# Gathering 32 left-over columns on ScalarE instead of GpSimd, three blocks ahead, in a four-layer graph network

### What is the reference?

```python
# s = x[:, :64], v = x[:, 64:].reshape(N, 32, 3); node rows are 160 wide
sc  = concat([s @ W_s, einsum('nud,uv->nvd', v, W_v)])     # the linear map of the node row
agg = segment_sum(messages(f(x)[src], edge_attr, w(edge_scalars)), dst, N)
conv = lin(agg)
# layer 0: out = x + lin(agg / den)          layer 1: out = cos(a) * sc + sin(a) * conv
# layer 2: out = sc + alpha * conv           layer 3: pre = attr * (sc + conv); out = gated(pre)
x = layernorm(x + out)
```

### What was edited?

In layers 1 to 3 the copy of the 32 left-over columns into XR leaves GpSimd's loop for ScalarE's, where it stands after the copy out of PSUM and is made three blocks ahead instead of two. It waits for the load of the block's rows and for the transposes of two blocks before, as it did. The first three copies are interleaved with the first two copies out of PSUM. ScalarE's loop ends its rolled part earlier, so that the last five blocks are written out.

```diff
@@ GpSimd, node stage
-                def rest_rows(tr):
-                    b, q = tr.b, tr.m
-                    gp.wait_ge(S4["nldx"][q], node_dma(l, tr, PERX))
-                    gp.sem_inc(go, 1)
-                    if tr.has(-2, NTRIPS):
-                        gp.wait_ge(S["pe_ring"], cnt(ph, "pe_ring", tr.shift(-2)))
-                        gp.sem_inc(go, 1)
-                    gp.tensor_copy(XR[b][:, :].rearrange("p (t f) -> p t f", t=T), X[q][:, :, 0:32])\
-                      .then_inc(S["xr_done"], 1)
-                if l:
-                    rest_rows(Trip(0, 0))
-                    rest_rows(Trip(0, 1))
                 def node_trip(tr):
-                    if l and tr.has(2, NTRIPS):
-                        rest_rows(tr.shift(2))
@@ ScalarE, node stage
+                def rest_rows(tr):
+                    b, q = tr.b, tr.m
+                    ac.wait_ge(S4["nldx"][q], node_dma(l, tr, PERX))
+                    if tr.has(-2, NTRIPS):
+                        ac.wait_ge(S["pe_ring"], cnt(ph, "pe_ring", tr.shift(-2)))
+                    ac.copy(XR[b][:, :].rearrange("p (t f) -> p t f", t=T), X[q][:, :, 0:32])\
+                      .then_inc(S["xr_done"], 1)
-                for g in range(AHEAD[l]):
-                    rows_t(Trip(0, g))
+                if l:
+                    rest_rows(Trip(0, 0))
+                    rest_rows(Trip(0, 1))
+                rows_t(Trip(0, 0))
+                if l:
+                    rest_rows(Trip(0, 2))
+                rows_t(Trip(0, 1))
                 def node_trip(tr):
                     if tr.has(AHEAD[l], NTRIPS):
                         rows_t(tr.shift(AHEAD[l]))
+                    if l and tr.has(3, NTRIPS):
+                        rest_rows(tr.shift(3))
                     if l == 3 and tr.has(1, NTRIPS):
                         gates(tr.shift(1))
-                trips(ac, NTRIPS, node_trip, NBUF)
+                trips(ac, NTRIPS, node_trip, NBUF, NBUF - 1)
```

### Where does the old version spend its time?

One profiled execution on the slowest core, in us unless ns is written; L12 is line 12 of the kernel. 1 busy time (PEld: TensorE's weight loads), 2 busy tenths in 40 slices (PEclk: granted clock), 3 DMA queues, 4 the chain that ended last, 5 costly groups with the idle time before them and its releaser, 6 DMA issues.

```text
span 6237.0 us, 96593 instructions
## 1 busy us (share of the span) xinstructions
PE 4116.5 (66%) x19079; PEld 3169.3 (51%) x19079; DVE 4099.3 (66%) x12820; ACT 2446.3 (39%) x4998; POOL 4042.3 (65%) x4997
## 2 busy tenths in 40 slices
PE   2688888888566677755556877555589995333333
PEld 1466666666455444445554544455545554333333
DVE  2688888888699545468886455455556664555555
ACT  1233333333255433336664333366644442222223
POOL 2567777777244688867677888688877884444444
PEclk9778777787687788866557888766689997666666
DMA  6311111111388322235553222355522222333332
GB/s 198 100 34 36 36 34 36 35 35 36 99 233 234 100 53 53 53 104 165 160 164 85 54 55 55 100 178 178 180 61 61 62 62 79 101 101 104 105 101 91
DMA packets 760874, 594.35 MB, mean 95 GB/s; under 512 B 307759, under 2 KB 643135, under 8 KB 760720
## 3 DMA queue, kind: packets, MB, share of 16 engines
q1 hardware_dynamic: 603152, 449.29, 24.3%
q0 software_dynamic: 157568, 143.55, 9.7%
HBM read 361.87 MB, written 245.17 MB: 97 GB/s over the span
## 4 chain that ended last, share of the span: by engine, by line
DVE 24%; PE 23%; issue 20%; POOL 18%; DMA 6%; ACT 3%; SPq 3%; POOLq 1%; DVEq 0%; ACTq 0%
PE ps L1176 6%; POOL agg L822 5%; POOL nrs L876 3%; PE ps L1400 3%; DMA agg<-OUT,scid 3%; PE ps L1260 3%; POOL G L792 3%; PE ps L1286 2%; DVE nbs L1892 2%; DMA es_in<-in_edge_attr 2%; DVE angk L1825 2%; PE ps L1348 2%; SPq L680 1%; DVE R L1841 1%; PE ps L1290 1%
## 5 line engine op out<-in xcount | busy, mean ns | idle before, releaser
L822 POOL DMA_INDIRECT agg<-OUT,scid x800 | 1045.2, 1306 | 329.6 <-issue 253.0
L1176 PE MATMUL ps<-ident,X 128*128 128x128 f32 x1176 | 291.5, 396 | 1118.0 <-POOL XR L891 1058.4
L1561 DVE TENSOR_TENSOR PR<-ps,WT 128x500 f32<-128x500 f32 (+1 forms) x500 | 329.6, 676 | 713.1 <-PE ps L1348 689.8
L1176 PEld LDWEIGHTS ps<-ident,X 128*128 128x128 f32 x1176 | 191.8, 201 | 1158.5 <-issue 1158.5
L1400 PE MATMUL ps<-nwm,WT 128*128 128x128 f32 (+1 forms) x3136 | 709.1, 399 | 0.0
L1400 PEld LDWEIGHTS ps<-nwm,WT 128*128 128x128 f32 x3136 | 665.2, 299 | 2.3
L792 POOL DMA_INDIRECT G<-tab_a,gidx x400 | 516.7, 1292 | 140.6 <-issue 134.5
L1286 PE MATMUL ps<-rb,PR 128*125 128x193 f32 (+2 forms) x1600 | 539.0, 424 | 95.5 <-ACT O L1057 43.0
L1124 ACT COPY WT<-ps 128x640 f32<-128x640 f32 x392 | 271.3, 692 | 835.8 <-PE ps L1176 835.2
L792 POOL DMA_INDIRECT Y<-in_x,gidx x300 | 413.2, 1377 | 208.6 <-issue 208.3
L912 POOL TENSOR_TENSOR R<-R,X 128x768 f32<-128x768 f32 x98 | 145.2, 1482 | 505.9 <-DVE R L1841 505.9
(11 more groups left out here) (257 smaller groups left out, 11056.0 us busy)
## 6 DMA issues: line engine op xcount, KB each, us to landing
X<-tab_a SPq DMA_DIRECT2D x196, 322.0 KB, 3.7
agg<-zeros SPq DMA_DIRECT2D x24, 1568.0 KB, 19.1
AG<-agg SPq DMA_DIRECT2D x98, 384.0 KB, 3.0
tab_a<-Y SPq DMA_DIRECT2D x100, 322.0 KB, 4.1
AG<-agg SPq DMA_DIRECT2D x98, 328.0 KB, 4.1
AG<-agg SPq DMA_DIRECT2D x98, 324.0 KB, 3.3
AG<-agg SPq DMA_DIRECT2D x98, 322.0 KB, 3.3
X<-tab_b SPq DMA_DIRECT2D x98, 322.0 KB, 3.8
```

The lines of the kernel that those rows point to most:

```text
L822: gp.indirect_dma_start(agg[:, :], bass.IndirectOffsetOnAxis(ap=scid[b][:, j:j + 1], axis=0), OUT[b][:, j, :], None, bounds_check=AROWS - ...
L1176: return pe.transpose(dst, src, ident[0:parts, 0:parts])
L1561: ve.tensor_tensor(PR[c][0:w, :], psF[0:w, c, 0:EC], wT[tr.b][c][0:w, 0:EC], ALU.mult)\
```

### How fast was the old version?

| what | before |
|---|---|
| time, median of 3 | 6241.25 us |
| profiled execution, its own time | 6238.83 us |
| its span | 6237.0 us |
| mean granted TensorE clock | 0.764 |
| busy: PE, DVE, POOL, ACT | 66%, 66%, 65%, 39% |
| L1176 (transposes) waited for XR of L891 | 1058.4 us, 276 times |
| mean DMA rate | 95 GB/s |

### Faster or slower?

The edit saved 7.4% of the run time.

| | before | after |
|---|---|---|
| median of the runs | 6241.64 us (4 runs) | 5777.29 us (4 runs, 5772.55 to 5792.09) |
| ratio to before | | 0.9257, 95% interval 0.9232 to 0.9282 |
| profiled execution, its span | 6238.83 us, 6237.0 us | 5781.43 us, 5779.6 us |
| mean granted TensorE clock | 0.764 | 0.78 |

The account below looks back on a forecast made before the run. The prediction took a ring of waits to bound the last node stage, with no engine full, and VectorE to limit it once opened. Its terms: 6241 - 418 - 5 - 28 = 5790 us, range 5735 to 5885.

Parts of the forecast that it names:

- The ring of waits: Last node stage: no engine full, PE waits 6.5 us a block for GpSimd's XR copy; 10.17 us a block.
- VectorE becomes the limit of that stage: Last node stage: VectorE needs 5.74 us a block, 5.9 with small gaps; 98 x 4.27 = 418 us less.
- DMA traffic would go from 99 to about 171 GB/s: Last node stage: traffic rises to near the 164 GB/s that the node stage at 2736 us moves.
- The first of the three stages: Node stage at 2736 us: VectorE is 89% busy, so it gains next to nothing, 5 us.
- In the middle stage GpSimd, 78% busy with chained small steps, sets the pace: Stage at 3850 us: GpSimd loses a 0.29 us copy per block, 28 us less.
- ScalarE, idle for 46%, has room for it: Stage at 3850 us: what ScalarE adds, some 0.3 us a block, fits in its idle 46%.
- The way to the other side: Ring merely closes through in-order ScalarE; each of 294 blocks pays 0.3 us more: 6330 us; slower given 0.03.

### Why the prediction came out, and where its terms missed

The main cause of the 464 us is the lead of one block in the last node stage. Before, TensorE's transposes of block g+2 waited for a copy that GpSimd came to only after the inverse norms of the block before (in program order it opens GpSimd's next turn), the products of block g+1 stood behind those transposes in TensorE's queue, and VectorE, GpSimd and again the copy waited for the products: a ring of 10.13 us a block in which no engine was more than 53% busy. With the copy made for block g+3, TensorE still waits for it, 2.1 instead of 6.5 us a block, but the products now end 1.2 us before VectorE comes free for them. Both halves of the change were run alone:

| 97 blocks of N3 | two blocks ahead | three blocks ahead |
|---|---|---|
| GpSimd copies | 982.7 us | 552.8 us |
| ScalarE copies | 902.9 us | 553.1 us |

On either engine the lead opens the ring, to within 0.3 us of the same length; on ScalarE without it 350 us of the 430 are lost again, and the kernel took 6137 us in its single run. On GpSimd with it the kernel took 5794 us. The kernel before took 6234 us on that chip.

Point by point:

- *The ring of waits, and that a turn of lead opens it*: held, shown by the table.
- *VectorE becomes the limit of that stage, 5.74 us of its work a block, 5.9 with gaps*: held in kind, a little long in size. The stage took 5.70 us a block, and between two additions in its middle lie 5.62 us. VectorE is 92% busy in it. With the statistics there taken over half the columns, 0.35 us less of VectorE's work a block, it shortened by 32.5 us. The term was 418 us; it measured 429.6.
- *DMA traffic would go from 99 to about 171 GB/s without becoming a limit*: held; it measured 174 GB/s at 54% of the DMA engines.
- *The first of the three stages, with VectorE 89% busy, gains 5 us*: it gained 2.1 us. GpSimd was freed of its 0.29 us copy there and waited longer for ScalarE's sines instead. In the middle of the stage, from 2850 to 3250 us, that wait rose by 13.2 us over 66 blocks, 0.20 us each (total, times, longest; before, then after):

```profile
POOL co L929 <- ACT sc L1132: 75.7, 66, 1.7
...
POOL co L917 <- ACT sc L1125: 88.9, 66, 1.9
```

- *In the middle stage GpSimd, 78% busy with chained small steps, sets the pace, so its copy comes off in full, 28 us; ScalarE, idle for 46%, has room for it*: the limit held, the size and both shares did not. The 78% and the 46% came from a stretch that begins 140 us before that stage; inside it GpSimd was 82% busy, ScalarE idle for 36%, and GpSimd's waits there were the 0.2 us between one dependent step and the next. The stage gained 22.3 us. The copy lasts 0.29 us, but GpSimd's next step starts before its recorded end, 0.24 us after its start in this block (start us, duration us, work):

```profile
4201.42 0.29 POOL L891 COPY XR<-X 128x128 f32<-128x128 f32 x1
4201.66 0.20 POOL L934 TENSOR_TENSOR co<-co,X 128x4 f32<-128x4 f32 x1
```

  On average over 86 blocks it was 0.25 us, so the term is about 24 us, not 28. Nor is the gain only the copy's removal from GpSimd: the lead alone, with GpSimd still copying, gave 7.3 us, and the other engine alone, without the lead, 18.9 us. Together the halves gave less than the sum of the two.
- *The way to the other side, a ring closed through ScalarE*: that ring exists as soon as the lead is taken away, but even then the kernel is not slower than before (6137 against 6234 us on that chip).

The predicted 5790 us was 13 us above the measured 5777 us. The terms made 451 us; the two spans differ by 457.4 us, with 11.6 us more than forecast from the last stage, 8.6 us less from the other two and 3.4 us from outside the three. That the total came out so close is in part luck, as the misses of the stages have opposite signs. The medians differ by another 7 us, as the two profiled executions are not the median ones.

What VectorE's 5.62 us are made of is worth a look. Its product of a 128x384 tile in the last stage (L1885) takes 1.83 us, a sum of the same size (L1889) 0.67 us. The start of the stage, in the kernel in which GpSimd copies three blocks ahead, shows what makes the difference; there GpSimd's big product (L912) happened to meet another instruction of VectorE:

```profile
5228.12 1.48 POOL L912 TENSOR_TENSOR R<-R,X 128x768 f32<-128x768 f32 x1 [0.29 <-DVE R L1842]
5228.25 1.62 DVE L1884 TENSOR_TENSOR R<-R,SGN 128x256 f32<-128x256 f32 x1 [0.31 <-ACT SGN L1146]
...
5229.80 0.64 DVE L1886 TENSOR_TENSOR R<-R,SGN 128x384 f32<-128x384 f32 x1
```

The 128x256 product, 0.41 us elsewhere, took 1.62 us and ended 0.27 us after GpSimd's, and the 128x384 product, for once after it, took 0.64 us. So, by an estimate from these durations (1.83 less 0.64 us), about 1.2 us of each block of VectorE's new limit is time behind GpSimd's product. The Trainium skill, SBUF — State Buffer, sections "Who interferes with whom" and "Summary: rules for kernel authors", states that a VectorE instruction with two SBUF inputs contends with a GpSimd instruction that reads SBUF, and that the one that issues second blocks until the first finishes; this trace agrees, apart from the 0.14 us by which the blocked product ended sooner than the full 0.41 us after the other. What removing that overlap would give was not run.

### What carries over to other kernels?

When no engine of a stage is full, write down who releases whom across one turn and look for the instruction that one engine reaches last and another needs first. Here making it one block earlier was worth far more than moving it; making it cheaper was not run. Take the gain from the busiest engine's unbroken stretch in the same stage: here it was read as 5.74 us a block before the change, and the stage fell to 5.70. Before a share is read for a stage, find where the stage starts and ends by an instruction that only it has. And when a change does two things, run each alone: on one chip the lead alone took the time from 6234 to 5794 us, by 440 us, and the other engine alone to 6137 us, by 97 us. The two together gave 464 us, so such gains cannot be added: once the lead had opened the ring, the other engine was worth some 17 us more (16.9 us over the three stages).

### What did the runs show of the hardware?

- The same copy of 128x128 f32 took 289 ns on GpSimd and 301 ns on ScalarE (medians over 294 copies): between these two engines the move was nearly neutral in duration.
- In the first node stage VectorE's L1825, on a tile of only 128x8, took 0.17 us alone and about 1.4 us beside GpSimd's 1.42 us sum of 128x640. That is one SBUF input, so not the case of the two products above. The same section of the Trainium skill (SBUF — State Buffer, "Who interferes with whom") names tensor_scalar among the operations that can, when their operands meet its conditions, enter a mode which takes the shared ports; the durations agree with it.
- Which instruction of VectorE is hit is not fixed. In the kernel with ScalarE copying two blocks ahead this one took 172 ns in the median (at most 1448), in the changed kernel 1393 ns, yet the first node stage took 589.7 us there (2730.9 to 3320.6) and 586.4 us here. The delay falls on the next steps of the same chain instead. From 2850 to 3250 us (busy us, mean ns of one | idle before), first in the changed kernel, then with ScalarE two blocks ahead, where the line numbers are two lower:

```profile
L1825 DVE TENSOR_SCALAR angk<-angk 128x8 f32<-128x8 f32 x67 | 80.3, 1198 | 2.3
L1827 DVE SCALAR_TENSOR_TENSOR ang<-angk,ang 128x8 f32<-128x8 f32 x198 | 32.9, 166 | 6.7
...
L1823 DVE TENSOR_SCALAR angk<-angk 128x8 f32<-128x8 f32 x66 | 26.2, 396 | 2.3
L1825 DVE SCALAR_TENSOR_TENSOR ang<-angk,ang 128x8 f32<-128x8 f32 x198 | 82.9, 419 | 6.8
```

  The two lines together are busy for 113.2 us in the changed kernel and for 109.1 us with ScalarE two blocks ahead, and the step before them for 11.5 and 19.4 us. So the step that got cheaper by 0.8 us had only handed its delay on.
